# One order of calls for another: all five queues and the PSUM assignment of a fused two-layer kernel, the same instructions

### What is the reference?

```python
xn = layernorm(x)
# layer 0: causal window attention (16 heads of 8, 128 keys back) mixed by a gate with
# attention over 64 pooled latent tokens; plus a ternary linear layer
q, k, v = split(xn @ qkv_w + qkv_b)
local  = softmax(mask(q k^T / sqrt(8))) v
remote = softmax(mask(rq rk^T / sqrt(8))) rv @ rout_w      # rk, rv from means of 4 tokens
gate   = sigmoid(local @ gl_w + remote @ gr_w)
attn0  = (gate * local + (1 - gate) * remote) @ out_w + out_b
xf     = layernorm(xn, eps=1e-3) * gamma + beta
most   = max(abs(xf)) over ALL 32 sequences                # one number
w_q    = round_to_ternary(weight / mean(abs(weight)))
ffn0   = clip(xf * 128 / most) @ w_q * (most * mean(abs(weight)) / 128)
x = x + attn0 + ffn0
xn = layernorm(x)
# layer 1: hyperbolic attention, and four ternary linear layers
t, s   = cosh(|u|), sinh(|u|) u / |u|    for u in q, k
dist   = arccosh(max(tq tk^T - sq sk^T, 1 + 1e-7))
attn1  = (softmax(causal(-dist**2 / sqrt(8))) * spike) v @ W_out
h      = silu(xn @ w1) * (xn @ w2)
ffn1   = gelu(gelu(h @ h1) @ h2) @ w3                      # 128 -> 512 -> 512 -> 512 -> 128
x = x + attn1 + ffn1
```

### What was edited?

The list of calls of every queue (SyncE, VectorE, GpSimd, ScalarE, TensorE) is put in another order, and `BANK_USES` is rewritten to match: a tile can sit in another buffer than before. Every call is still made once, by the same engine, with the same operands. `chunk 0` is loaded ahead of `first` and `x`; `scales` and both deep weight matrices are loaded behind the first read-back. ScalarE's wait for the constant fills, which stood ahead of everything, now stands in `clear_queries`, its first use, behind the first table load; VectorE does the fills first. The transposition of the window maxima waits for the last one of the new order. ScalarE has 24 table loads before and after.

```diff
@@ BANK_USES, each list rewritten; two of them, cut
     "unit0": [
-        (0, "max2"), (0, "max3"), (6, "z"), (0, "exp5"), (0, "exp2"), (0, "exp3"), (1, "max5"), (1, "max3"), (1, "max2"), (1, "exp5"), (1, "exp4"),
...
-        (1, "sub2"), (3, "f1_0"), (3, "f1_2"), (2, "sub2"), (3, "min1"), (3, "min3"), (3, "min4"), (2, "av1"), (3, "sub0"), (3, "sub1"), (3, "sub4"),
+        (0, "z"), (2, "z"), (3, "z"), (0, "max0"), (0, "max3"), (0, "max1"), (5, "z"), (0, "exp5"), (0, "exp2"), (0, "exp3"), (1, "max5"),
...
+        (3, "f2"), (3, "f3"),
     "unit1": [
...
-        (1, "av1"), (2, "sub3"), (3, "min0"), (3, "min2"), (3, "f2"), (3, "f3"),
...
+        (2, "av1"), (2, "f3"), (3, "sub1"), (3, "sub2"), (3, "sub4"),
@@ SyncE
             load("early")
+            load_chunk(0)
             load("first")
             load_x()
-            load_chunk(0)
             load_chunk(1)
             load_chunk(2)
             load_chunk(3)
             load("rest")
+            load_ternary()
             load("near")
-            load_scales()
             load("first_bf")
-            load_ternary()
             write_parts(0, 0)
-            load_deep(1)
             unstack(0, 0)
             shift_ones()
+            load_scales()
+            load_deep(1)
             load_deep(0)
-            write_parts(0, 1)
             stack_maxima(0, 0)
             stack_maxima(0, 1)
+            write_parts(0, 1)
             unstack(0, 1)
+            load("rest_bf")
             write_parts(0, 2)
-            load("rest_bf")
@@ VectorE, the start
+            constants()
             value_weights()
+            chunk_moments(0)
+            chunk_scales(0)
             latent_gates()
             moments0()
-            constants()
             scales()
+            normed(0)
             scales_again()
-            normed(0)
-            chunk_moments(0)
             chunk_moments(1)
-            chunk_scales(0)
-            chunk_scales(1)
             normed(2)
@@ ScalarE
             def clear_queries():
+                act.wait_ge(consts_set, 1)
...
-            act.wait_ge(consts_set, 1)
             S.preload_act_table_set(SQRT)
+            clear_queries()
+            chunk_roots(0)
+            half_normed(1)
             deviation()
             deviation_again()
-            chunk_roots(0)
+            half_normed(0)
             transposes0(0)
+            operands0(0)
             chunk_roots(1)
-            operands0(0)
-            half_normed(1)
...
             S.preload_act_table_set(GELU)
             gelu3(2)
+            gelu2(3)
             S.preload_act_table_set(LOG_EXP)
+            weights1(3, 0)
+            weights1(3, 1)
             log(3, 3)
-            weights1(3, 0)
+            log(3, 4)
             weights1(3, 2)
-            log(3, 4)
-            weights1(3, 1)
-            values_shifted(3)
+            y1_copied(2)
             weights1(3, 3)
-            y1_copied(2)
             weights1(3, 4)
-            S.preload_act_table_set(GELU)
-            gelu2(3)
             attended1(3)
             y1_copied(3)
+            S.preload_act_table_set(GELU)
             gelu3(3)
@@ TensorE
             def maxima_t(layer, s):
...
-                    use(f"max{UNITS - 1}", s).wait_drained(pe)
+                    use(f"max{LAST_MAXIMA[s]}", s).wait_drained(pe)
...
@@ TensorE, the end of its list
             squares_by_key(3, 0)
-            attended_t(1, 2)
+            y1_t(2)
+            squares_by_key(3, 1)
+            feed3(3, 0)
+            feed3(3, 1)
             squares_by_key(3, 2)
-            feed_out(2)
-            squares_by_key(3, 1)
             squares_by_key(3, 3)
-            y1_t(2)
             squares_by_key(3, 4)
-            project_out(2)
+            feed3(3, 2)
             attend(1, 3, 0)
             attend(1, 3, 1)
-            feed3(3, 0)
+            project_out(2)
             attended_t(1, 3)
-            feed3(3, 1)
-            feed3(3, 2)
+            feed3(3, 3)
             y1_t(3)
-            feed3(3, 3)
+            feed_out(2)
             project_out(3)
             feed_out(3)
```

More of the change, by code:

```diff
@@ L1068, in _ @@
+            latent_projections(3)
+            minkowski(1)
+            clamp_cosh(0, 3)
+            clamp_cosh(0, 4)
+            heads_reduced(0, 3)
+            heads_reduced(0, 4)
+            remote_bias(2)
+            gate_values(1, "f1_2")
+            minima(0)
             attended(2, 0)
-            minima(0)
             attended(2, 1)
             window_maxima(3, 0)
-            window_maxima(3, 1)
-            window_maxima(3, 4)
             gate_logits(2)
             sum_cosh(0, 2)
+            window_maxima(3, 4)
@@ L1164, in _ @@
             heads_reduced(3, 4)
+            minima(3)
             sum_cosh(3, 1)
-            minima(3)
-            sum_cosh(3, 3)
+            spiked_norm(2)
             sum_cosh(3, 2)
             square_log(3, 0)
+            shift_lo("mT1", 1, 3)
             sum_cosh(3, 4)
-            shift_lo("mT1", 1, 3)
+            sum_cosh(3, 3)
             square_log(3, 2)
-            output(1)
-            spiked_norm(2)
             square_log(3, 3)
@@ L1348, in _ @@
             window(0, 3)
+            deep_weights(0)
             normed_again(3)
             split(0, 2)
+            residual0(1)
+            residual0(2)
+            clip_input(0)
+            clip_input(1)
             latent_scaled(1)
             power1(0)
+            clip_input(2)
             window(1, 5)
@@ L1388, in _ @@
             window(3, 2)
+            clip_input(3)
             window(3, 4)
             window(3, 3)
+            sum_cosh(1, 1)
+            sum_minima(1)
             sum_cosh(1, 0)
-            sum_cosh(1, 1)
+            sum_cosh(1, 4)
+            square_log(1, 0)
+            residual0(3)
+            residual1(1)
+            square_log(1, 1)
             values1(1)
-            sum_cosh(1, 4)
-            sum_minima(1)
-            square_log(1, 0)
-            square_log(1, 1)
             power1(3)
@@ L2247, in _ @@
             half_t(1)
+            half_t(2)
+            half_t(3)
             project_latent(0)
-            half_t(2)
+            half_t(4)
             input_t(1)
-            half_t(3)
+            window_scores(0, 0)
+            window_scores(0, 4)
+            window_scores(0, 5)
             project0(1)
+            window_scores(0, 3)
+            window_scores(0, 2)
             latent_scores(0)
-            half_t(4)
-            window_scores(0, 0)
-            window_scores(0, 5)
@@ L2273, in _ @@
-            extremes_t()
-            scores_by_key(0, 3)
-            latent_weights_t(0)
-            project0(2)
-            latent_attend(0)
+            project_values0(0)
+            scores_by_key(0, 5)
+            scores_by_key(0, 1)
+            latent_weights_t(0)
+            scores_by_key(0, 0)
+            scores_by_key(0, 2)
+            scores_by_key(0, 4)
+            scores_by_key(0, 3)
+            extremes_t()
+            input_t(2)
+            latent_attend(0)
+            project_latent(1)
@@ L2278, in _ @@
+            attend(0, 0, 0)
+            latent_scores(1)
             latent_project(0)
-            latent_scores(1)
-            project_values0(1)
-            attend(0, 0, 0)
             attend(0, 0, 1)
             window_scores(1, 0)
+            window_scores(1, 5)
+            project0(2)
+            attended_t(0, 0)
+            window_scores(1, 3)
+            window_scores(1, 4)
+            window_scores(1, 2)
+            window_scores(1, 1)
+            mixed_t(0)
+            project_values0(1)
@@ L2318, in _ @@
             attended_t(0, 1)
+            window_scores(2, 0)
+            window_scores(2, 2)
+            embedded_t(0)
             feed2(0, 1)
-            embedded_t(0)
-            window_scores(2, 0)
             feed2(0, 2)
+            latent_attend(2)
             mixed_t(1)
@@ L2325, in _ @@
             layer0_out(1)
-            window_scores(2, 1)
+            window_scores(2, 5)
             window_scores(2, 3)
             feed3(0, 0)
+            window_scores(2, 1)
+            normed1_t(1)
             feed3(0, 1)
-            window_scores(2, 2)
             window_scores(2, 4)
             feed3(0, 2)
-            window_scores(2, 5)
-            normed1_t(1)
-            feed3(0, 3)
             maxima_t(0, 2)
             feed1(1, "f1_0")
-            latent_project(2)
-            feed1(1, "f1_2")
+            feed3(0, 3)
+            project_values0(2)
             cosh_scores(0, 0)
@@ L2387, in _ @@
             scores_by_key(3, 5)
[L2388 to L2391 removed]
             scores_by_key(3, 1)
             scores_by_key(3, 4)
[L2394 to L2403 removed]
+            attended_t(1, 0)
+            scores_by_key(3, 0)
+            cosh_scores(1, 0)
+            embedded_t(2)
+            scores_by_key(3, 2)
+            scores_by_key(3, 3)
+            cosh_scores(1, 2)
+            y1_t(0)
```

(57 more changed lines are left out.)

485 lines of the change are left out of this document (220 added, 265 removed), and 29 rows, old and new, of the table BANK_USES.

### What does the profiler show before the change?

The page is one execution under the profiler, slowest core; times in us unless marked ns, Lnnn a source line. Parts: engine busy times, 40 slices in busy tenths (PEclk is TensorE's granted clock), DMA queues, the critical chain, the costliest instruction groups (busy, mean ns, idle before and its releaser), DMA issues.

```text
span 308.0 us, 7026 instructions; the slowest of 8 cores (303.0 to 308.0 us)
## 1 busy us (share of the span) xinstructions
PE 239.4 (78%) x2766; PEld 187.9 (61%) x2766; DVE 231.5 (75%) x475; ACT 214.1 (70%) x317; POOL 131.3 (43%) x172
## 2 busy tenths in 40 slices
PE   0042578778869999987699896999983799999985
PEld 0022454645445778765377785787963587889874
DVE  2599997987997578579969874999996935987211
ACT  0239885784324743269688895999998989999901
POOL 2039019549202840447883751864407090325000
PEclk9999975799996999999969997999997879999999
DMA  6999995015610424544100071450000081000000
GB/s 163 310 330 320 243 245 173 2 33 106 157 52 0 101 37 139 138 139 107 36 0 2 2 227 48 141 139 0 2 3 0 7 244 45 2 2 20 2 19 17
DMA packets 33157, 28.91 MB, mean 94 GB/s; under 512 B 1476, under 2 KB 30692, under 8 KB 32484
## 3 DMA queue, kind: packets, MB, share of 16 engines
q1 hardware_dynamic: 33124, 28.46, 33.2%
HBM read 19.48 MB, written 8.91 MB: 92 GB/s over the span
## 4 chain that ended last, share of the span: by engine, by line
PE 48%; DVE 22%; ACT 8%; DMA 8%; issue 6%; POOL 4%; SPq 1%; DVEq 0%; ACTq 0%; POOLq 0%
PE pu L2207 11%; PE pav L2207 7%; DMA k_st<-scr 3%; PE pm L2228 3%; DMA scr<-parts 3%; DVE zmin L685 3%; DMA x<-in_x_own 3%; DVE nmax L705 2%; ACT prob L1548 2%; PE pu L1970 2%; PE pav L2013 2%; PE pu L2013 2%; PE pav L1986 2%; DVE pst L575 2%; DVE zs L908 2%
## 5 line engine op out<-in xcount | busy, mean ns | idle before, releaser
L685 DVE TENSOR_REDUCE zmin<-zc 128x8 f32<-128x1024 f32 (+1 forms) x20 | 23.8, 1212 | 0.3
L1287 POOL TENSOR_TENSOR zs<-zc,zs 128x1024 f32<-128x1024 f32 x7 | 16.6, 2367 | 16.6 <-ACT zc L1607 16.6
L2207 PE MATMUL pu<-hid,h1t 128*128 128x256 f32 x96 | 22.7, 383 | 0.5 <-DVEq L926 0.4
L1606 ACT ACTIVATE zs<-zc 128x1024 f32<-128x1024 f32 x20 | 20.9, 1046 | 0.1
L705 DVE TENSOR_REDUCE nmax<-pu 128x4 f32<-128x768 f32 (+1 forms) x18 | 17.5, 993 | 4.6 <-PE pu L1902 4.6
L1292 POOL TENSOR_TENSOR zs<-zs 128x1024 f32<-128x1024 f32 x7 | 14.2, 2046 | 15.6 <-ACT zs L1649 15.6
L1607 ACT ACTIVATE zc<-zc 128x1024 f32<-128x1024 f32 x20 | 20.8, 1042 | 0.0
L1649 ACT ACTIVATE zs<-zs 128x1024 f32<-128x1024 f32 x20 | 20.5, 1045 | 0.0
L1548 ACT ACTIVATE prob<-pu 128x1024 f32<-128x1024 f32 x17 | 16.9, 1026 | 4.5 <-PE pu L1970 4.5
L2207 PEld LDWEIGHTS pu<-hid,h1t 128*128 128x128 f32 x96 | 17.5, 190 | 3.5 <-DVEq L926 0.7
L2054 PE MATMUL pm<-pack_early,xn 128*128 128x128 f32 x16 | 3.8, 325 | 18.8 <-POOL xf L1226 16.7
(11 more groups left out here) (313 smaller groups left out, 762.7 us busy)
## 6 DMA issues: line engine op xcount, KB each, us to landing
scr<-parts SPq DMA_DIRECT2D x16, 192.0 KB, 2.6
scr<-parts SPq DMA_DIRECT2D x8, 384.0 KB, 3.3
zc<-in_x_all SPq DMA_DIRECT2D x2, 1024.0 KB, 13.2
zs<-in_x_all SPq DMA_DIRECT2D x2, 1024.0 KB, 16.2
scr<-parts SPq DMA_DIRECT2D x16, 128.0 KB, 3.1
q_st<-scr SPq DMA_DIRECT2D x8, 256.0 KB, 5.0
k_st<-scr SPq DMA_DIRECT2D x8, 256.0 KB, 5.7
q_st<-scr SPq DMA_DIRECT2D x4, 512.0 KB, 4.9
```

The lines of the kernel that those rows point to most:

```text
L685: V.tensor_reduce(out=dst, in_=src, axis=AX_X, op=ALU.min).then_inc(min_taken.sem, 1)
L1287: G.tensor_tensor(zs[:, c], zc[:, c], zs[:, c], ALU.add).then_inc(sum_done[n], 1)
L1606: S.activation(low, z, ACT.Sqrt, bias=(MIN_COSH - 1.0) / 2, scale=0.5)
L2207: last = PE.matmul(u.ap[:, c * T:(c + 1) * T], w[:, k, c * P:(c + 1) * P], src[:, k, :], start=(k == 0), stop=(k == HC - 1))
```

### What were the times without the change?

| what | value |
|---|---|
| median of 3 runs | 308.49 us (308.38 to 308.66) |
| span of the profiled execution, slowest core | 308.0 us |
| spans of the 8 cores | 303.0 to 308.0 us |
| TensorE matmul busy | 239.4 us (78%) |
| TensorE weight load busy | 187.9 us (61%) |
| VectorE busy | 231.5 us (75%) |
| ScalarE busy | 214.1 us (70%) |
| GpSimd busy | 131.3 us (43%) |
| chain that ended last | TensorE 48%, VectorE 22%, ScalarE 8%, DMA 8%, issue 6%, GpSimd 4% |

### What was predicted before the run?

No engine alone was taken to bound the kernel, but a chain of waits changing engine every few microseconds. 308.5 us less 4 at the start and 1 at the end, middle zero, gave 303.5 us, 8 in 10 between 297 and 309.5.

### Faster or slower?

Run time went up by 3.3%.

The kernel after took 318.5 us (median of 4 runs, 318.19 to 319.45) against 308.58 us (308.38 to 308.84) for the kernel before on the same chip: ratio 1.033, interval 1.0311 to 1.0348. It is 3.3% slower, 9.9 us, where 303.5 us was predicted. In some executions of any kernel here the cores of one die show a lower granted clock than the others and the time is some per cent longer; ratios and medians leave these executions out, and where a kernel has no other, single cores at the usual clock are compared.

What follows compares the result with a forecast made beforehand.

Steps and rivals of the forecast that it cites:

- the start: Before the first window scores: loads moved behind the read-back 5 us, earlier table load 1.3 us, against later `x`; net 4 us earlier.
- the end: From attention's last exponential to the last gelu: 2.5 us saved by earlier `feed3` parts, 1.5 us given back; net 1 us.
- the middle: Between start and end: instructions kept, new waits and better overlap not summed, put at zero with a wide spread.
- the strongest way to the other side: Middle: new PSUM assignment and later latent work of sequence 3 make TensorE wait some 7 us more; 311 us; slower 0.20.
- The saving: Last exponential of attention to last gelu, 12 us: three `feed3` parts and the gelu before them run earlier; 2.5 us saved.
- The price: Stretch that the `feed3` parts move into, where TensorE is already busy 19.65 of 20 us: 1.5 us given back.

### Why was the prediction wrong?

Predicted were 303.5 us, 5 faster; measured were 318.5 us against 308.6, 9.9 slower. The sum was made of three terms: 4 us saved at the start, 1 us saved at the end, and nothing in the middle.

**The main cause.** The order of the calls behind about 205 us. From the transposed attention of sequence 3 of layer 0 to the hyperbolic embedding of that sequence the kernel before needs 33.4 us on every core and the kernel after 38.4 to 41.6; its slowest core needs 8.2 us more than the kernel before. From the embedding to the end both need about 67.7 us. A kernel with the order of before up to 205 us and the order of after behind it took 318.3 us, ratio 1.029 (1.0249 to 1.0331): that stretch took 39.6 to 41.8 us on its eight cores, and on the slowest TensorE was idle there for 14.9 us, against 5.8 before and 12.6 after. A kernel with the order of after up to 112 us and that of before behind it had 33.4 to 33.8 us in the stretch. So another order there loses the time even when all that comes ahead of it is as it was. (It isn't the stretch of after to the letter: two feed-forward steps that after makes earlier lie in it, one feed-forward step of sequence 1 and the feed-forward product of sequence 0 don't, and what the seam between the two orders costs is in its time.) Which of the calls moved there is to blame isn't shown.

**What happens in that stretch.** TensorE, VectorE and ScalarE each run their lists in order, and three sequences' work meets there. Two chains release attention of layer 1 of sequence 1, and both are late. One is the output projection of sequence 3 (216.7 us before, 224.8 after), its norm and projections, the inner products at 238 to 240 us, GpSimd's power series, the embedding at 249.1. The other is the roots of sequence 2 on ScalarE (from 227.5 us before, from 232.0 after) and the exponentials of sequence 1 behind them, which end at 247.0, 2.1 us ahead of the embedding. With the whole first chain brought forward the embedding was 3.9 us earlier, but the last exponential ended at 252.5 us, 5.5 us later, and the cores at the usual clock took 317.0 to 319.5 us instead of 313.6 to 316.8. With the output projection alone put ahead nothing was gained (318.99 us): VectorE's next call waited 3.08 us for a score product whose PSUM buffer was still held.

**The clock in it.** The waits are not the whole 8.2 us. The kernel after has TensorE idle for 12.3 to 12.8 us in the stretch on every core. The three cores whose granted clock stayed at 1.00 from 217 to 225 us need 38.4 to 38.8 us, 5.0 to 5.4 more than the kernel before; the four at 0.57 to 0.62 need 41.1 to 41.6. Two groups of products alone, the eight of the second feed-forward step and the sixteen of the feed-forward product of sequence 0, took 3.78 and 2.76 us on the slowest core and 1.99 and 1.95 at the full clock. So the lower clock is worth up to 3 us, and the slowest core is one that has it. That also bears on the repairs. With GpSimd's sums held back (316.68 us, 1.8 less by medians) all eight cores had 1.00 there and needed 38.8 to 39.0 us. With a feed-forward step of sequence 2 put into the 2.5 us in which TensorE waits for the gate of sequence 3, all eight had 1.00 and needed 38.1 to 38.5. With the output projection put ahead, alone or with two other edits, all eight had 0.57 to 0.79 and needed 40.6 to 41.7. No repair went below 38 us without losing more behind it.

**Where a lead went.** With that feed-forward step put into the wait for the gate both chains came earlier, the embedding by 3.6 us and the last exponential by 3.5, and attention behind them started 3.6 us earlier (246.63 us instead of 250.20). Yet the kernel took 318.67 us, and the slowest core ended only 0.6 us earlier. The lead was still 3.5 us at 275 us; from 281.5 to 296.5 us TensorE was busy without a break at a granted clock of 0.81 to 0.83, where the kernel after has 1.00 for the same work, and at 299 us 1.0 us of the lead was left.

**The step that failed.** The prediction put the middle at zero, because it keeps its instructions. The instructions are the same, but their waits aren't: this term was 8.2 us in one stretch of 42 us on the slowest core, of which some 5 are there at the full clock and some 3 go with the lower one. A change that rewrites every list has most of its effect where the lists interlock most, and there the sum had no term; nor had it one for the clock. The prediction did name TensorE waiting some 7 us more in the middle as the strongest way to the other side, and 6.8 us more idle time in that stretch (12.6 - 5.8) is what came. That agreement is in part luck. Its reasons were of another kind (the later latent work of sequence 3, the new PSUM assignment), and its 311 us were still 7.5 short. The late latent work doesn't hold the critical chain on the slowest core: attention of layer 0 of sequence 3 is 0.6 us later there. On the median core it is 3.4 us later, and 0.8 with one GpSimd product moved, the one under "The start". The PSUM buffers are seen to take part only where a held buffer delayed a score product.

**The start.** The prediction had the loads behind the read-back and the earlier table load save 4 us net, and it let this saving last to the end. The size was right: the first window scores start 5.0 us earlier on the slowest core (42.7 us instead of 47.7) and 3.3 us on the median core. But the lead didn't last. At the window scores of sequence 1 it was gone on the slowest core (76.3 us in both), and the median core was 2.7 us behind (76.4 us instead of 73.7). The largest known piece is one instruction: VectorE's last step of the ternary weights took 4.43 us instead of 0.29, beside a GpSimd product of 4.50 us, and TensorE then waited 5.61 us for what VectorE did behind it. With that product moved elsewhere the kernel took 316.25 us, 2.2 us less by medians; the median core was back at 73.5 us at sequence 1, and the slowest core's lead of 2.3 us there was there at the end too. The rest of the lead wasn't accounted for.

**The lock.** VectorE's busy time grew from 231.5 to 255.0 us with the same 475 instructions, so instructions got longer. Where a GpSimd sum or product with both operands in SBUF ran, short VectorE operations with all operands in SBUF took until it ended: 2.18 us instead of 0.43, 1.87 instead of 0.17, 1.39 instead of 0.19 in the gate of sequence 3, and they fell to the short values when GpSimd's sums were held back. A VectorE product of 128x256 elements that reads PSUM, between two of them and beside the same sums, kept its 0.41 us. GpSimd's sums took 2.33 us each beside them and when held back. The Trainium skill, page "SBUF — State Buffer", section "Who interferes with whom", says that VectorE's second port pair is shared with GpSimd, and that whoever issues first has it for the whole instruction while the other blocks. This case's trace agrees: the product of 4.50 us started 0.14 us ahead of the operation that took 4.43. The lock explains about 2 us at the ternary weights. At the gate the mix was transposed some 2.5 to 2.9 us earlier without it (6.5 us behind the transposed attention instead of 9.0 to 9.4), but the embedding came no earlier than on the cores of the kernel after that had the full clock, so no gain of its own is shown there. With both removed and the output projection ahead, the kernel still took 317.0 us.

**The end.** The prediction had 2.5 us saved between the last exponential of attention and the last gelu, and 1.5 given back. The saving was exact (12.0 us to 9.5). The price was mis-sized: from the embedding of sequence 3 to that last exponential the kernel after needs 52.2 us (249.1 to 301.3) and the kernel before 49.9 (240.3 to 290.2), so 2.3 us were given back, and the end as a whole is worth about 0.

**The range.** 297 to 309.5 us came from two terms that could be priced, and its upper edge left 1 us for all that couldn't. The upper end had to hold a loss in the interlocked stretch.

**What stays open.** No kernel was made that keeps the order of after and gets the time back. With a feed-forward step put into the gate's wait both chains came forward by 3.5 us and the end by 0.6, so that both must come forward together isn't the whole answer. What makes one core's clock fall at 217 us and another's not, with waits of 2.8 to 3.3 us from 207 to 225 us on all of them, isn't known. One mark sorts the kernels: the first cosine score product of sequence 2 starts 0.5 us behind the transposed attention of sequence 3 in the kernel before and in the kernel with the order of after up to 112 us only, and there the stretch takes 33 us; it starts 4.5 us behind it in the kernel after, 7.2 with the order of after up to 205 us, 10.0 with the order of before up to there, and there it takes 38 to 42. It stands ahead of the roots of sequence 2. That it is the cause wasn't tried. Neither was it separated what a seam between two orders costs by itself: the kernels that go back to the order of before at 205 and at 112 us took 319.0 and 321.4 us, with work falling due at the seam that the new order puts off.

### What carries over to other kernels?

When all lists of a tuned kernel are reordered at once, price the stretch where most chains meet, and not only the two ends: count TensorE's idle time between two marks there, and give the unpriced rest a range of its own on the slow side. A lead at the start is a gain only once the next marks show it, so compare the kernels at one mark per sequence, and on all cores: here the slowest core of the kernel before hid 3 us that the median core had lost ahead of 207 us. Where cores with the same lists differ, compare their granted clocks first; here that explained up to 3 of 8 us, and most of a lead of 3.5 us that went again. Where one stretch is late, look for a second chain that is nearly as late: with the first brought forward alone, the second one, 2 us ahead of it until then, was pushed back and set the pace.

### What was not expected of the hardware?

- A VectorE addition of 128x8 elements took 3.17 us beside a GpSimd product of 128x2048 elements (4.52 us), and 0.17 us without it. It ended when the product did, as did the operation of 128x128 elements that took 4.43 us. A VectorE reduction of 128x512 elements that ran during the same 4.52 us took 0.68 us, as without it.
- The wait goes the other way too: GpSimd's product of two 128x48 tiles, 0.30 us in the kernel before, took 1.78 us beside VectorE's sums of 128x1024 elements.
- Moving a long GpSimd operation moves the wait: the same 4.5 us product cost 4.1 us at one place and 3.0 us at the other, but only the first of them lay on the chain.
- The same waits didn't give the same clock. In the kernel after, two cores had TensorE idle for 3.3 and 3.1 us between 207 and 225 us; from 217 to 225 us one had a granted clock of 1.00, the other of 0.57. Eight products of the second feed-forward step took 1.99 us on the first and 3.78 us on the second. And with a feed-forward step put into the gate's wait the clock was 0.81 from 281.5 to 291.5 us with TensorE busy all the time.
